# First FFN layer: three relus an item from ScalarE to VectorE, three roundings and all gatings to ScalarE

## The chip, the cores and the metric

The kernel runs on the 8 cores of one Trainium2 chip. Each core takes two of the sixteen sequences and works alone, with no traffic between cores. A time is the device time of the slowest core in microseconds (us); the time of a kernel is the median of its runs.

## The reference, cut to what matters

Six blocks follow each other, each behind a layer norm: the first layer's FFN, its attention, its FFN again; then the same three of a second layer. `x` has 16 x 256 tokens of 128 numbers, all float32. The change touches the first layer's FFN, which runs twice:

```python
def _mlp(x, w_fc, w_proj):
    return jnp.square(jax.nn.relu(x @ w_fc.T)) @ w_proj.T
probs = softmax(flat @ router_w.T)                # 8 experts
topk_p, topk_i = top_k(probs, 2)                  # weights of the best two, normed to sum 1
for e in range(8):
    out = out + _mlp(flat, w_fc[e], w_proj[e]) * combine[:, e:e + 1]
out = out + _mlp(flat, shared_fc, shared_proj)    # d_ff = 512 each
x = x + 0.5 * out
```

## The kernel before, in words

**Phases and items.** `PHASES = ("F0", "A0", "F0", "F1", "A1", "F1")`. F0 is the first layer's FFN, A0 its attention, F1 and A1 are the second layer's. Each phase handles two items, `(ph, 0)` and `(ph, 1)`, one sequence of 256 tokens each. The four F0 items are (0, 0), (0, 1), (2, 0) and (2, 1).

**Units.** An F0 item has nine MLPs of 512 hidden rows, that is 36 chunks of 128, taken as 18 units `c` of two chunks (NU0, L33). Units 0 and 1 are the shared MLP on the normed tokens, units 2 to 17 the eight experts in four pairs of four units each. Every expert is computed for every token: the token is multiplied by the square root of its gate first (zero where the expert isn't chosen), and relu and square make the gate's full weight of it.

**Precision.** A float32 operand of TensorE is split into a rounded high part (float32r) and the low rest; a product is three matmuls of 256 columns: high x high, high x low, low x high (`three`, L1278).

**One unit** goes through these steps, each by one engine and with a semaphore to the next:
- up (TensorE, L1355): six matmuls into PSUM bank `g % 3`, `g` being the running number of the unit; the bank must have been read by the relu of unit `g - 3`
- relu (ScalarE, `act_of`, L734): `r_f <- bank`, 128 x 512; a ring of four `r_f`
- square (ScalarE, `square_of`, L743): `h_f <- r_f`
- rounding (GpSimd, `parts_of_unit`, L605 to L614): `hhi <- h_f`
- rest (VectorE, `lo_of`, L1104): `hlo = h_f - hhi`
- down (TensorE, L1373): six matmuls into the item's accumulator, five units later (LAG = 5), so that TensorE alternates up(c) and down(c - 5).

**A pair of experts** needs gated tokens: `xe`, two tiles for each of the two experts, made from `xn` and `gate`. GpSimd makes those of the first expert (`gated_x`, L593 to L603, two operations 128 x 128, semaphore `xe_ready`), ScalarE those of the second (`gated_x`, L712 to L721, semaphore `xe_by_act`). They are due in units 1, 3 and 7 for pairs 1, 2, 3, and pair 0 of the next item in unit 15 (GATED_X, L205, `gated_at`, L229). TensorE turns them in units 0, 3, 6 and 10 (`turn_xe`, L1312), ScalarE rounds the result (`xe_hi_of`, L723, xehi), VectorE makes the rest (`xe_lo_of`, L1098, xelo) one unit later, and the ups of the pair, units 2, 6, 10 and 14, wait for xelo.

**Order.** Every engine works its own list in order; a wait holds all behind it. The lists of an F0 item are `f0_item` of ScalarE (L793), of VectorE (L1133) and of TensorE (L1445), and `ffn_item` of GpSimd (L619). In unit c ScalarE has: a weight piece's rounding if one is due, relu c, xehi if due, square c, gating if due, and `prepare` (L759: the accumulator copy of the item before at unit 4, the next item's xthi at 9, the exp or sigmoid of its gate at 12). VectorE has: the rest of a weight piece, `prepare` (L1110: in unit 5 the x add of the item before and the layer norm's statistics of the next, in 7 xn, in 9 xtlo, from 11 on the gate steps of GATE_DVE, L214), xelo if due, and lo of unit c - 1. TensorE turns xn in unit 9 (L1290) and runs the next item's router in unit 11 (L1301). GpSimd also makes rstd in unit 6 (L582) and the gate's square root in unit 13 (L587).

**Weights** come by DMA in pieces of 768 columns through four stage buffers; ScalarE (L791) or GpSimd (L580) rounds a piece, VectorE makes its rest (L939) and so frees the buffer, for which SP's queue waits. The first FFN's w0 comes during (0, 0), the attention's wqkv during (0, 1), the second layer's w1 during both items of phase 2; F1 starts when the last piece of w1 is split (L1494).

TAKES (L70) says for each unit which engine does which step, and `Made` (L93) turns that into semaphores and counts.

Of the kernel before, what the change touches and what calls it, by code (L numbers as in the profile page):

```python
# [12 lines left out]
ALU = mybir.AluOpType  # L13
ACT = mybir.ActivationFunctionType
# [10 lines left out]
BT = 2  # L25
# [10 lines left out]
PAIRS = E0 // 2  # L36
# [6 lines left out]
UPB = 3  # L43
# [3 lines left out]
RR = 4  # L47
# [8 lines left out]
PHASES = ("F0", "A0", "F0", "F1", "A1", "F1")  # L56
LAST = len(PHASES) - 1
POOL_LO = (6, 7, 9, 10, 11, 13, 14, 15)


def takes(kind, c):


    if kind == "F1":
        return dict(act="act", h="dve", hi="act", lo="pool" if c in POOL_LO else "dve")
    return dict(act="act", h="act", hi="pool", lo="dve")


# [140 lines left out]
A_ACTS = (20, 22)  # L209
# [19 lines left out]
def gated_at(it, c):  # L229

    jobs = [(it, q) for when, q in GATED_X if when == c and (q or it == 0)]
    return jobs + ([(1, 0)] if it == 0 and c == NU0 - 3 else [])
# [24 lines left out]
def build(nc, x_in, w0_in, router_in, wqkv_in, wout_in, w1_in, bias1_in, const_in, sel_in,  # L257
          wa1_in, bqk1_in, wo1_in, brow1_in, out):
    with ExitStack() as ctx:
        def sem(name):  # L260
            return ctx.enter_context(nc.semaphore(name))
# [32 lines left out]
        xn = place("xn", [P, 2, BT, D], F32)  # L294
# [19 lines left out]
        gate = place("gate", [P, 2, BT, E0], F32)  # L314
# [29 lines left out]
        r_f = place("r_f", [P, RR, 2 * N], F32, r)  # L344
# [3 lines left out]
        xe = place("xe", [P, 2, 2, BT, D], F32, region_e())  # L348
# [82 lines left out]


        up_done = Signal(sem("up_done"), **UNITS)
        act_made = Made("act", {"act": sem("act_by_act")})
        h_made = Made("h", {"act": sem("h_by_act"), "dve": sem("h_by_dve")})
        hi_made = Made("hi", {"act": sem("hi_by_act"), "pool": sem("hi_by_pool")})
        lo_made = Made("lo", {"dve": sem("lo_by_dve"), "pool": sem("lo_by_pool")})
        down_done = Signal(sem("down_done"), **UNITS)
        xe_ready = Signal(sem("xe_ready"), F0=PAIRS)
        xe_by_act = Signal(sem("xe_by_act"), F0=PAIRS)  # L440
        xe_turned = Signal(sem("xe_turned"), F0=PAIRS)
        xe_hi = Signal(sem("xe_hi"), F0=PAIRS)
# [28 lines left out]
        def slot(ph, it, c):  # L471

            return up_done.at(ph, it, c)
# [88 lines left out]
        def _(pool):  # L562
# [27 lines left out]
                nc.gpsimd.tensor_tensor(g_sq[:].rearrange("p t k -> p (t k)"), g_w[:].rearrange("p t k -> p (t k)"),  # L590
                                        phalf[:], ALU.pow).then_inc(gate_sqrt.sem, 1)

            def gated_x(ph, it, q):  # L593

                if q == 0:
                    pool.wait_ge(gate_dve.sem, gate_dve.at(ph, it, gate_dve.per["F0"]))

                if xe_turned.past(ph, it, q - 1):
                    pool.wait_ge(xe_turned.sem, xe_turned.at(ph, it, q - 1))
                for j in range(BT):  # L600
                    ins = nc.gpsimd.tensor_scalar(xe[:, q % 2, 0, j, :], xn[:, it, j, :],  # L601
                                                  gate[:, it, j, 2 * q:2 * q + 1], 1.0, ALU.mult, ALU.mult)
                ins.then_inc(xe_ready.sem, 1)  # L603

            def parts_of_unit(ph, it, c):  # L605

                g, n = slot(ph, it, c), width(ph, c)
# [11 lines left out]
            def ffn_item(ph, it):  # L619
                nxt = following(ph, it)  # L620
                for c in range(UNITS[PHASES[ph]]):
                    pieces_hi(ph, it, c)
                    if PHASES[ph] == "F0":
                        for item, q in gated_at(it, c):
                            gated_x(ph, item, q)
                    if c == 6 and (ph, it) == (3, 0):

                        pool.wait_ge(down_done.sem, down_done.at(ph, it, 0))
                        nc.gpsimd.memset(probs1[:, :, 128:192], 0.0).then_inc(probs_zeroed, 1)
                    if c == RSTD[PHASES[ph]] and nxt:  # L630
                        rstd_of(*nxt)
                    if c == GATE_SQRT.get(route_kind(ph, nxt)):
                        sqrt_of(*nxt)
                    if attention_behind(ph, it) is A1:
                        for name, i in A1.early_at(c - 1):
                            if name == "QK":
                                parts_of(ph + 1, 0, i)
                    parts_of_unit(ph, it, c)
# [44 lines left out]
        def _(act):  # L683
# [28 lines left out]
            def gated_x(ph, it, q):  # L712

                act.wait_ge(gate_dve.sem, gate_dve.at(ph, it, gate_dve.per["F0"]))

                if xe_turned.past(ph, it, q - 1):
                    act.wait_ge(xe_turned.sem, xe_turned.at(ph, it, q - 1))
                for j in range(BT):
                    ins = nc.scalar.activation(xe[:, q % 2, 1, j, :], xn[:, it, j, :], ACT.Identity,
                                               scale=gate[:, it, j, 2 * q + 1:2 * q + 2])  # L720
                ins.then_inc(xe_by_act.sem, 1)  # L721

            def xe_hi_of(ph, it, q):  # L723

                act.wait_ge(xe_turned.sem, xe_turned.at(ph, it, q + 1))

                if q >= 2:
                    act.wait_ge(up_done.sem, up_done.at(ph, it, SHU + PAIR_UNITS * (q - 1)))
                elif (ph, it) != (0, 0):
                    act.wait_ge(up_done.sem, up_done.at(ph, it, 0) - (1 - q) * PAIR_UNITS)  # L730
                nc.scalar.activation(xehi[:, q % 2, :, :].rearrange("p e n -> p (e n)"), bank[4 + q % 2][:],
                                     ACT.Copy).then_inc(xe_hi.sem, 1)
# [10 lines left out]
            def square_of(ph, it, c):  # L743
                g = slot(ph, it, c)
                act.wait_ge(*act_made.at(g))

                if g >= HR:
                    act.wait_ge(*lo_made.at(g - HR))
                nc.scalar.activation(h_f[:, g % HR, :], r_f[:, g % RR, :], ACT.Square).then_inc(h_made.by(g), 1)  # L749
# [43 lines left out]
            def f0_item(ph, it):  # L793
                for c in range(NU0):
                    pieces_hi(ph, it, c)
                    if ph == 0 or it or c >= len(A_ACTS):
                        act_of(ph, it, c, ACT.Relu)
                    if (ph, it, c) == (2, 0, 0):
                        gated_x(ph, it, 0)
                    if c in TURN_XE and (ph, it, c) != (0, 0, 0):  # L800
                        xe_hi_of(ph, it, TURN_XE[c])
                    square_of(ph, it, c)
                    if (ph, it, c) == (0, 0, 0):
                        gated_x(ph, it, 0)
                    if (ph, it, c) == (0, 0, 1):
                        xe_hi_of(ph, it, 0)
                    for item, q in gated_at(it, c):
                        if (ph, item, q) != (0, 0, 0) and (item, q) != (0, 0):
                            gated_x(ph, item, q)
                    prepare(ph, it, c)  # L810
                tail(ph, it)
# [118 lines left out]
        def _(dve):  # L930
# [167 lines left out]
            def xe_lo_of(ph, it, q):  # L1098
                dve.wait_ge(xe_hi.sem, xe_hi.at(ph, it, q + 1))
                nc.vector.tensor_tensor(xelo[:, q % 2, :, :].rearrange("p e n -> p (e n)"), bank[4 + q % 2][:],  # L1100
                                        xehi[:, q % 2, :, :].rearrange("p e n -> p (e n)").bitcast(F32),
                                        ALU.subtract).then_inc(xe_lo.sem, 1)
# [25 lines left out]
            def tail(ph, it):  # L1128
                nxt = following(ph, it)
                if nxt is None:  # L1130
                    x_add(ph, it, TAIL)

            def f0_item(ph, it):  # L1133
                for c in range(NU0):
                    pieces_lo(ph, it, c)
                    prepare(ph, it, c)
                    if c - 1 in TURN_XE:
                        xe_lo_of(ph, it, TURN_XE[c - 1])
                    if c >= 1:
                        lo_of(ph, it, c - 1)  # L1140
                lo_of(ph, it, NU0 - 1)
                tail(ph, it)

            def mult_of(ph, it, c):

# [131 lines left out]
        def _(pe):  # L1277
# [32 lines left out]
                mm.then_inc(logits.sem, 1)  # L1310

            def turn_xe(ph, it, q):  # L1312
                pe.wait_ge(xe_ready.sem, xe_ready.at(ph, it, q + 1))
                pe.wait_ge(xe_by_act.sem, xe_by_act.at(ph, it, q + 1))
                if q < 2 and it == 0 and ph:

                    if q == 0:
                        pe.wait_ge(ot_ready.sem, ot_ready.at(ph - 1, 2, -1))
                    else:
                        pe.wait_ge(x_added.sem, x_added.at(ph - 1, 1, 1))  # L1320

                if xe_lo.past(ph, it, q - 1):
                    pe.wait_ge(xe_lo.sem, xe_lo.at(ph, it, q - 1))
                for e in range(2):
                    for j in range(BT):
                        n = e * BT + j
                        mm = nc.tensor.transpose(bank[4 + q % 2][:, n * P:(n + 1) * P], xe[:, q % 2, e, j, :], ident)
                mm.then_inc(xe_turned.sem, 1)
# [450 lines left out]
```

## Time and profile before

| | us |
|---|---|
| median of 3 runs (lowest, highest) | 419.25 (418.89, 419.5) |
| profiled execution | 419.76 |
| its span, slowest core (all cores 413.4 to 418.0) | 418.0 |
| TensorE matmuls busy | 364.0 |
| VectorE busy | 298.2 |
| ScalarE busy | 294.8 |
| GpSimd busy | 210.3 |

The profile is that of the slowest core, core 1. The span runs from the first to the last instruction; 1.8 us of the execution lie around it. Busy time is the time in which an engine has work running. The durations of matmuls overlap, so a busy TensorE is not a TensorE at its peak. A releaser is the instruction whose semaphore ended a wait. An expression such as `hhi<-h_f` names what an instruction writes and reads. A row of the windows view has the stretch, its length, the busy us with the number of instructions of TensorE's matmuls (PE), its weight loads (PEld), VectorE (DVE), ScalarE (ACT) and GpSimd (POOL), or of the one engine asked for, then TensorE's granted clock as a share of full speed (PEclk), the DMA engines' busy share and GB/s.

### The profile page before, as it was taken

To read this page: it belongs to the slowest core of one execution; us is meant where nothing else is said; L and a number is where in the kernel's file an instruction comes from. 1 tells how busy PE (TensorE), PEld (TensorE's weight loads), DVE (VectorE), ACT (ScalarE), POOL (GpSimd) and SP (SyncE) were. 2 spreads that over 40 slices of the span, in tenths; PEclk is the share of its full clock that TensorE was granted. 3 is DMA by queue.
4 is the path that set the end of the run, shared out by engine and by line. 5 is a ranking of instruction groups with operands and counts; after the bars stand their busy time and mean duration, and the time that the engine had idled before them with its cause. 6 is when DMAs were issued, how large, how long until landed. Compare 5 with 4: busy or idle time off the path is not lost.

```text
span 418.0 us, 8626 instructions; the slowest of 8 cores (413.4 to 418.0 us)
## 1 busy us (share of the span) xinstructions
PE 364.0 (87%) x2868; PEld 320.9 (77%) x2868; DVE 298.2 (71%) x882; ACT 294.8 (71%) x708; POOL 210.3 (50%) x314
## 2 busy tenths in 40 slices
PE   2399889999999889887996998999799989798996
PEld 2298789986777569877996897989567657797995
DVE  4689879836566647986795878855768855868753
ACT  2588689767875549876894676666879965586772
POOL 2679578624444428875661255055558650134153
PEclk9999999999999999996998998999979999999999
DMA  7627402200000001212200100000000000000000
GB/s 170 182 78 196 127 0 77 78 0 2 2 2 2 2 1 41 66 49 75 72 26 0 28 2 0 2 0 2 2 2 2 0 2 2 0 2 0 14 2 13
DMA packets 7998, 13.80 MB, mean 33 GB/s; under 512 B 1329, under 2 KB 4274, under 8 KB 7954
## 3 DMA queue, kind: packets, MB, share of 16 engines
q1 hardware_dynamic: 7954, 13.26, 11.4%
q8 instruction: 23, 0.38, 0.4%
q14 instruction: 21, 0.17, 0.1%
HBM read 12.99 MB, written 0.26 MB: 32 GB/s over the span
## 4 chain that ended last, share of the span: by engine, by line
PE 50%; DVE 22%; issue 11%; POOL 9%; ACT 5%; DMA 2%; SPq 1%; DVEq 0%; POOLq 0%; ACTq 0%
PE bank L1280 11%; PE bank L1281 10%; PE bank L1282 10%; DVE hlo L1107 5%; PE bank L1616 4%; POOL hhi L614 4%; DVE h_f L1155 3%; PE bank L1639 3%; PE bank L1487 2%; PE bank L1605 2%; POOL xe L601 2%; PE bank L1582 2%; DMA stage<-in_w 2%; DVE xn L964 2%; PE bank L1607 2%
## 5 line engine op out<-in xcount | busy, mean ns | idle before, releaser
L741 ACT ACTIVATE r_f<-bank 128x512 f32<-128x512 f32 (+1 forms) x140 | 81.9, 585 | 19.9 <-PE bank L1282 18.8
L1107 DVE TENSOR_TENSOR hlo<-h_f,hhi 128x512 fp32r<-128x512 f32 (+1 forms) x108 | 84.5, 796 | 14.1 <-POOL hhi L614 12.1
L614 POOL TENSOR_SCALAR hhi<-h_f 128x512 fp32r<-128x512 f32 x72 | 60.6, 845 | 28.7 <-ACT h_f L749 27.6
L668 POOL TENSOR_SCALAR probs<-probs,rsums 128x128 f32<-128x128 f32 (+1 forms) x128 | 51.1, 412 | 44.0 <-DVE rsums L1198 43.8
L1155 DVE TENSOR_TENSOR h_f<-bank,r_f 128x512 f32<-128x512 f32 x64 | 43.9, 689 | 37.3 <-PE bank L1487 34.3
L617 POOL TENSOR_TENSOR hlo<-h_f,hhi 128x512 fp32r<-128x512 f32 x32 | 42.1, 1318 | 50.5 <-ACT hhi L757 50.5
L847 ACT ACTIVATE probs<-masked,negmax 128x128 f32<-128x128 f32 (+1 forms) x128 | 53.5, 421 | 19.1 <-DVE negmax L1184 18.6
L757 ACT ACTIVATE hhi<-h_f 128x512 fp32r<-128x512 f32 (+1 forms) x68 | 42.0, 618 | 34.8 <-DVE h_f L1155 33.9
L1184 DVE CUSTOM_DVE_ANT_0 masked<-bank,consts 128x128 f32<-128x128 f32 (+1 forms) x128 | 36.0, 319 | 34.8 <-PE bank L1607 34.3
L1280 PE MATMUL bank<-xehi,w0hi 128*128 128x256 f32 x128 | 39.4, 308 | 10.3 <-DVE xelo L1100 8.1
L749 ACT ACTIVATE h_f<-r_f 128x512 f32<-128x512 f32 x72 | 45.4, 632 | 2.3 <-DVE hlo L1107 0.6
L1280 PE MATMUL bank<-hhi,w0hi 128*128 128x256 f32 x144 | 42.9, 298 | 0.8 <-ACT acc_sb L695 0.8
L1280 PE MATMUL bank<-xthi,w1hi 128*128 128x256 f32 x132 | 39.6, 300 | 4.1 <-DVE w1lo L939 4.1
L1280 PE MATMUL bank<-hhi,w1hi 128*128 128x256 f32 x132 | 42.1, 319 | 0.8 <-ACT acc_sb L695 0.8
L1281 PE MATMUL bank<-hlo,w0hi 128*128 128x256 f32 x144 | 41.0, 285 | 0.0
L1282 PE MATMUL bank<-hhi,w0lo 128*128 128x256 f32 x144 | 41.0, 285 | 0.0
L1281 PE MATMUL bank<-xtlo,w1hi 128*128 128x256 f32 x132 | 38.2, 289 | 0.0
L1282 PE MATMUL bank<-xthi,w1lo 128*128 128x256 f32 x132 | 37.9, 287 | 0.0
L585 POOL TENSOR_TENSOR rstd<-var,nhalf 128x2 f32<-128x2 f32 x12 | 10.5, 877 | 53.2 <-DVE var L959 53.2
L1282 PE MATMUL bank<-xehi,w0lo 128*128 128x256 f32 x128 | 37.2, 291 | 0.0
L1281 PE MATMUL bank<-xelo,w0hi 128*128 128x256 f32 x128 | 37.2, 291 | 0.0
L1281 PE MATMUL bank<-hlo,w1hi 128*128 128x256 f32 x132 | 36.8, 279 | 0.0
(164 smaller groups left out, 1065.7 us busy)
## 6 DMA issues: line engine op xcount, KB each, us to landing
stage<-in_w SPq DMA_DIRECT2D x23, 384.0 KB, 3.3
stage<-in_wqkv SPq DMA_DIRECT2D x4, 384.0 KB, 4.3
wout<-in_wout SPq DMA_DIRECT2D x1, 512.0 KB, 6.4
sel<-in_sel SPq DMA_DIRECT2D x1, 384.0 KB, 7.6
stage<-in_wa SPq DMA_DIRECT2D x1, 384.0 KB, 3.1
x<-in_x SPq DMA_DIRECT2D x2, 128.0 KB, 5.1
wo<-in_wo SPq DMA_DIRECT2D x1, 256.0 KB
out<-x SPq DMA_DIRECT2D x2, 128.0 KB, 2.3
```

Source lines behind the costliest of these rows:

```text
L614: nc.gpsimd.tensor_scalar(hi, h, 1.0, 1.0, ALU.mult, ALU.mult).then_inc(hi_made.by(g), 1)
L617: nc.gpsimd.tensor_tensor(lo, h, hi.bitcast(F32), ALU.subtract).then_inc(lo_made.by(g), 1)
L668: ins = nc.gpsimd.tensor_scalar(p, p, rsums[:, u % PR, t:t + 1], 1.0, ALU.mult, ALU.mult)
L741: nc.scalar.activation(r_f[:, g % RR, 0:n], bank[g % UPB][:, 0:n], func).then_inc(act_made.by(g), 1)
L749: nc.scalar.activation(h_f[:, g % HR, :], r_f[:, g % RR, :], ACT.Square).then_inc(h_made.by(g), 1)
L757: nc.scalar.activation(hhi[:, g % RING, 0:n], h_f[:, g % HR, 0:n], ACT.Copy).then_inc(hi_made.by(g), 1)
L847: ins = nc.scalar.activation(dst, src, ACT.Exp, bias=negmax[:, u % PR, t:t + 1], scale=-1.0, accum_out=sums[:, u % PR, t:t + 1])
L1107: nc.vector.tensor_tensor(hlo[:, g % RING, 0:n], h_f[:, g % HR, 0:n], hhi[:, g % RING, 0:n].bitcast(F32), ALU.subtract).then_inc(lo_made.b ...
L1155: ins = nc.vector.tensor_tensor(h, bank[gate_bank(ph, it, c)][:], r, ALU.mult)
L1280: nc.tensor.matmul(o, whi, vhi, start=start, stop=False)
L1281: nc.tensor.matmul(o, whi, vlo, start=False, stop=False)
L1282: return nc.tensor.matmul(o, wlo, vhi, start=False, stop=stop)
```

## The change

In units 5, 10 and 15 of every F0 item VectorE makes the relu, directly from the bank, in its step for unit c ahead of lo(c - 1); ScalarE leaves that relu out and rounds h itself (`hi_of`, L751) one unit later, ahead of square c + 1 there; GpSimd leaves that rounding out. GpSimd's gating goes away with its semaphore: ScalarE gates both experts of a pair, four operations where it had two, and TensorE's turning waits for `xe_by_act` alone. Results are the same numbers.

```diff
+RELU_BY_DVE = (5, 10, 15)
 def takes(kind, c):
...
+    if c in RELU_BY_DVE:
+        return dict(act="dve", h="act", hi="act", lo="dve")
     return dict(act="act", h="act", hi="pool", lo="dve")
...
-        act_made = Made("act", {"act": sem("act_by_act")})
+        act_made = Made("act", {"act": sem("act_by_act"), "dve": sem("act_by_dve")})
...
-            def gated_x(ph, it, q):
-                if q == 0:
-                    pool.wait_ge(gate_dve.sem, gate_dve.at(ph, it, gate_dve.per["F0"]))
-                if xe_turned.past(ph, it, q - 1):
-                    pool.wait_ge(xe_turned.sem, xe_turned.at(ph, it, q - 1))
-                for j in range(BT):
-                    ins = nc.gpsimd.tensor_scalar(xe[:, q % 2, 0, j, :], xn[:, it, j, :],
-                                                  gate[:, it, j, 2 * q:2 * q + 1], 1.0, ALU.mult, ALU.mult)
-                ins.then_inc(xe_ready.sem, 1)
...
-                for j in range(BT):
-                    ins = nc.scalar.activation(xe[:, q % 2, 1, j, :], xn[:, it, j, :], ACT.Identity,
-                                               scale=gate[:, it, j, 2 * q + 1:2 * q + 2])
+                for e in range(2):
+                    for j in range(BT):
+                        ins = nc.scalar.activation(xe[:, q % 2, e, j, :], xn[:, it, j, :], ACT.Identity,
+                                                   scale=gate[:, it, j, 2 * q + e:2 * q + e + 1])
                 ins.then_inc(xe_by_act.sem, 1)
...
             def f0_item(ph, it):
                 for c in range(NU0):
                     pieces_hi(ph, it, c)
-                    if ph == 0 or it or c >= len(A_ACTS):
+                    if c not in RELU_BY_DVE and (ph == 0 or it or c >= len(A_ACTS)):
                         act_of(ph, it, c, ACT.Relu)
...
+                    if c - 1 in RELU_BY_DVE:
+                        hi_of(ph, it, c - 1)
                     square_of(ph, it, c)
...
                         xe_lo_of(ph, it, TURN_XE[c - 1])
+                    if c in RELU_BY_DVE:
+                        relu_of(ph, it, c)
                     if c >= 1:
                         lo_of(ph, it, c - 1)
...
+            def relu_of(ph, it, c):
+                g = slot(ph, it, c)
+                dve.wait_ge(up_done.sem, up_done.at(ph, it, c + 1))
+                dve.wait_ge(*h_made.at(g - RR))
+                nc.vector.tensor_scalar(r_f[:, g % RR, :], bank[g % UPB][:], 0.0, None, ALU.max).then_inc(act_made.by(g), 1)
...
             def turn_xe(ph, it, q):
-                pe.wait_ge(xe_ready.sem, xe_ready.at(ph, it, q + 1))
                 pe.wait_ge(xe_by_act.sem, xe_by_act.at(ph, it, q + 1))
```

## Rows read from the trace of the kernel before

**Rows 1.** Part 4 of the page: the chain that ended last, by line.
```profile
PE bank L1280 11%; PE bank L1281 10%; PE bank L1282 10%; DVE hlo L1107 5%; PE bank L1616 4%; POOL hhi L614 4%; DVE h_f L1155 3%; PE bank L1639 3%; PE bank L1487 2%; PE bank L1605 2%; POOL xe L601 2%; PE bank L1582 2%; DMA stage<-in_w 2%; DVE xn L964 2%; PE bank L1607 2%
```

**Rows 2.** Windows of items C, D, A, B: busy us (instructions) of each engine.
```profile
156.98:190.84 33.86, 27.63 (x221) 26.09 (x221) 28.94 (x58) 27.93 (x56) 28.47 (x35) 0.98 0.19 60
190.84:223.21 32.37, 27.94 (x212) 27.56 (x212) 26.74 (x54) 26.58 (x47) 18.63 (x24) 0.91 0.15 44
20.37:54.76 34.39, 30.29 (x221) 28.66 (x221) 30.82 (x61) 26.68 (x52) 25.79 (x31) 1.00 0.44 124
54.76:86.44 31.68, 31.16 (x259) 30.85 (x260) 24.08 (x34) 25.05 (x47) 21.80 (x28) 1.00 0.17 51
```

**Rows 3.** Waits, 150 to 224 us: total us, times, longest.
```profile
POOL hhi L614 <- ACT h_f L749: 19.4, 16, 5.0
```

**Rows 4.** By tile (min/median/max ns); last, by line, 150 to 190 us.
```profile
L614 POOL TENSOR_SCALAR hhi<-h_f x72: 610/768/1431, 17.7 to 220.8; 128x512 fp32r<-128x512 f32 x72
L757 ACT ACTIVATE hhi<-h_f x68: 403/631/635, 227.3 to 410.6; 128x512 fp32r<-128x512 f32 x64, 128x256 fp32r<-128x256 f32 x4
...
L719 ACT ACTIVATE xe<-xn,gate x32: 385/390/405, 15.5 to 204.6; 128x128 f32<-128x128 f32 x32
L601 POOL TENSOR_SCALAR xe<-xn,gate x32: 363/367/1790, 15.6 to 204.1; 128x128 f32<-128x128 f32 x32
...
L1100 DVE TENSOR_TENSOR xelo<-bank,xehi x16: 672/678/692, 19.5 to 211.8; 128x512 fp32r<-128x512 f32 x16
...
L1107 DVE TENSOR_TENSOR hlo<-h_f,hhi 128x512 fp32r<-128x512 f32 x18 | 15.1, 857 | 3.8 <-POOL hhi L614 3.8
```

**Rows 5.** Timeline, ScalarE (ACT), D: start us, us, instruction [idle before].
```profile
196.95 0.68 ACT L719 ACTIVATE xe<-xn,gate 128x128 f32<-128x128 f32 x2
...
198.89 0.37 ACT L695 ACTIVATE acc_sb<-bank 128x256 f32<-128x256 f32 x1
...
201.31 0.60 ACT L741 ACTIVATE r_f<-bank 128x512 f32<-128x512 f32 x1 [0.91 <-PE bank L1282]
...
207.95 0.37 ACT L687 ACTIVATE xthi<-bank 128x256 fp32r<-128x256 f32 x1
```

**Rows 6.** Timeline of VectorE (DVE) in D.
```profile
200.60 0.42 DVE L979 SCALAR_TENSOR_TENSOR x<-bank,x 128x256 f32<-128x256 f32 x1 [1.25 <-PE bank L1344]
...
201.87 0.17 DVE L959 TENSOR_SCALAR var<-mv 128x2 f32<-128x2 f32 x1
...
204.14 0.68 DVE L1100 TENSOR_TENSOR xelo<-bank,xehi 128x512 fp32r<-128x512 f32 x1
...
208.35 0.42 DVE L970 TENSOR_TENSOR xtlo<-bank,xthi 128x256 fp32r<-128x256 f32 x1 [0.79 <-ACT xthi L687]
...
211.81 0.67 DVE L1100 TENSOR_TENSOR xelo<-bank,xehi 128x512 fp32r<-128x512 f32 x1
```

**Rows 7.** Timeline of TensorE (PE) in D.
```profile
199.40 0.36 PE L1280 MATMUL bank<-hhi,w0hi 128*128 128x256 f32 x1 [0.30 <-ACT acc_sb L695]
...
206.64 0.36 PE L1280 MATMUL bank<-xehi,w0hi 128*128 128x256 f32 x1
...
210.00 0.22 PE L1308 MATMUL bank<-router,xthi 128*128 128x128 f32 x1
...
223.21 0.39 PE L1280 MATMUL bank<-xthi,w1hi 128*128 128x256 f32 x1 [4.13 <-DVE w1lo L939]
```

**Rows 8.** Timeline of ScalarE, then TensorE, where C passes into D.
```profile
183.26 0.69 ACT L719 ACTIVATE xe<-xn,gate 128x128 f32<-128x128 f32 x2 [2.29 <-DVE gate L1037]
...
190.84 0.58 PE L1280 MATMUL bank<-xehi,w0hi 128*128 128x256 f32 x1 [3.06 <-DVE xelo L1100]
```

**Rows 9.** Timeline of GpSimd (POOL) at the start of A.
```profile
15.56 2.14 POOL L601 TENSOR_SCALAR xe<-xn,gate 128x128 f32<-128x128 f32 x2 [0.73 <-DVE gate L1037]
```

**Rows 10.** Windows of TensorE, as rows 2, behind the wait before 190.84.
```profile
190.80:197.60 6.80, 6.76 (x35) 0.57 0.20 58
197.60:204.00 6.40, 6.10 (x52) 1.00 0.21 64
```

More of the change, by code:

```diff
@@ L438, in build @@
         down_done = Signal(sem("down_done"), **UNITS)
-        xe_ready = Signal(sem("xe_ready"), F0=PAIRS)
         xe_by_act = Signal(sem("xe_by_act"), F0=PAIRS)
@@ L622, in ffn_item @@
                     pieces_hi(ph, it, c)
-                    if PHASES[ph] == "F0":
-                        for item, q in gated_at(it, c):
-                            gated_x(ph, item, q)
                     if c == 6 and (ph, it) == (3, 0):
```

## The prediction, made before the result was known

> **What bounds the kernel now.** I read the chain of waits first. It runs mostly through TensorE, but it also names VectorE's hlo, GpSimd's hhi and GpSimd's xe [rows 1]. These belong to the first layer's FFN, so I looked at its four items by window. I call them A, B (the first FFN phase) and C, D (the second one). Each takes 31.7 to 34.4 us for the same 18 units [rows 2]. B is full: TensorE is busy 31.16 of 31.68 us. A, C and D are not: TensorE idles 4 to 6 us in each, while VectorE, ScalarE and GpSimd are each busy 19 to 31 us. In the waits of the second FFN phase GpSimd stands first: it waits 19.4 us for ScalarE's square [rows 3]. So GpSimd has room, while ScalarE and VectorE run one long in-order queue each. In D between 196.95 and 208 us ScalarE's longest idle spell is 0.91 us [rows 5].
>
> **What is moved, and its prices** [rows 4, 5]. Per item:
> - GpSimd loses three roundings hhi (0.77 us median, 0.61 alone) and eight gates xe (0.37 each): up to 5.3 us of its queue.
> - ScalarE loses three relus (0.60), gains three roundings (0.63) and eight gates (0.39; two more add 0.68 to its queue, as a pair takes now). Its net is 4 x 0.68 + 0.1 = 2.8 us more.
> - VectorE gains three relus from a bank. The trace has no such operation. Nearest row: the subtract from a bank of the same 512 columns, 0.68, which has one operand more and so is the upper end; ScalarE's relu of the same bank, 0.60, is the lower one. I take 0.65, near the row of the same engine, so 2.0 us an item. VectorE also gets some back. Its hlo has the size of that subtract, but in 40 us around C 18 of them had a mean of 0.86: beside GpSimd's work they are slower, 0.18 each, 3.2 us in all, and the w1 pieces as well. A third of GpSimd's work goes, so about 1 to 1.6 us an item return. VectorE's load hardly changes.
>
> The Trainium skill ("SBUF — State Buffer", section "SBUF: two separate sides") says that GpSimd and a VectorE operation with two SBUF inputs take one port pair in turns, and that the other blocks. By it each rounding taken from GpSimd could give VectorE back up to its 0.61 us, which pays for the relu; the rows give about 0.4. That would favour the change, and I weigh it as a rival below.
>
> **The order is what costs.** VectorE reaches relu c late: in its step it comes behind the statistics, xn, the gate steps and xelo. It waits for up_done and for the square four units back; lo of unit c-1 is queued behind it. ScalarE's square c waits for it in order, and behind that stand relu c+1, xehi and the rounding of c. VectorE's next lo then waits for that rounding, with xn, xtlo and xelo behind. I walk D, putting the durations of its own rows one after another [rows 5 to 7]. One operation follows another on ScalarE after 0.53 (after a square), 0.63 (square after its relu) or 0.49 (xehi after a relu), as they do in its rows now.
> 1. Gates of pair 2 take four operations at 196.95 instead of two. Relu 4 and the copy of the accumulator slide from 198.89 to 199.45. TensorE's first down waits for just that copy at 199.40: **+0.55**.
> 2. The x add follows (200.60 becomes 201.15), and the last statistics (201.87) end at 202.6. Only now relu 5: to 203.25. ScalarE sat idle until its relu 6 at 201.31; now square 5 starts at 203.3, relu 6 at 203.85, xehi at 204.35, rounding 5 at 204.85 to 205.45. VectorE would be ready for lo 5 at 203.85 and stands 1.6 us. Then lo 5, xn (1.0) and xelo (204.14 becomes 207.0 to 207.7). TensorE's unit 10, at 206.64 now, starts at 207.7: **+0.5** more, 1.05 in all.
> 3. On ScalarE square 6, relu 7, square 7, four gates, relu 8, square 8, a w1 piece, relu 9 and square 9 put xthi from 207.95 to 211.5, and VectorE's xtlo from 208.35 to 211.9. The router's matmuls, at 210.00 now, wait until 212.3: **+1.25** more, 2.3.
> 4. Unit 14's xelo is next. VectorE has lo 8, relu 10, lo 9, a w1 piece and three gate steps ahead of xelo for pair 3: 211.81 becomes 216.0. TensorE needs it for unit 14: **+1.1** more, 3.4. From there to the last w1lo, for which TensorE waits until 223.21, VectorE had no pause and has none now. Relu 15 adds 0.65 and the lost GpSimd work returns some 0.4 to 0.8, so I add nothing. D: **+3.4**, and up to +5 if nothing is returned.
>
> B is D without gate steps behind: points 1, 2 and 3, **+2.2** (0.6, 0.5 and 1.1, the last at unit 14's xelo instead of the router).
> C has neither x add nor accumulator copy at unit 5, but the same chain: its statistics also stand ahead of relu 5, and its ScalarE was full already. Rounding 5 comes late for xn and xelo, **+1.1**; xthi, xtlo and the router **+1.1**. At its end the gates of D's pair 0 are the issue. They start at 183.26 [rows 8]. Now lo 13, relu 15 and square 15 (0.65, 0.65, 0.6) stand ahead of four gates (1.4) instead of two (0.7), and rounding 15 behind them. Only part arrives at xelo (TensorE's 190.84), as GpSimd's own gates and roundings no longer delay VectorE: **+0.4**. C: +2.6.
> A gains at the start: GpSimd's two gates take 2.14 us from 15.56 [rows 9], ScalarE's four take 1.4 from the same moment: **-0.75**. Then +1.1 and +1.1 as in C. At its end it has more slack to lose than C (VectorE is less late there), **+1.2**. A: +2.65.
> Sum: 2.65 + 2.2 + 2.6 + 3.4 = **+10.8 us**. The profiled execution took 419.76 (span 418.0 and 1.8 around it), so it gives 430.6; the median of the runs is 0.5 lower, so **430.0**. What lies behind (both attentions and the second layer) is unchanged and only starts later. No DMA is moved; SP's queue waits for w_lo, by whose lateness pieces come later too, which is in the walk.
>
> **Rivals.**
> *GpSimd's relief wins (faster).* For it: hhi and xe are in the chain of waits, the start gains 0.75, and VectorE gets back up to 1.6 us an item. In B the work is hidden. Sum: 0.75 and 0.75 each in A, C and D: -3.0, so **416.3**. It decides if rounding 5 is done before VectorE has finished lo 4, which is 1.6 us sooner than in point 2. Against it: GpSimd waits for ScalarE, not the other way. Chance 0.15.
> *Hidden (no change).* TensorE is at most five units behind, and only downs use that slack; if the late values all fell into it, there would be 419.3. Against it: xn, xtlo and xelo have no such slack. Chance 0.06.
> *Only ScalarE's queue counts.* If the relus on VectorE come in time, what stays is the 0.6 at the accumulator's copy in B and D, and half of the 2.8 us of load in C and D: +1.2 + 2.8 = +4, **423.3**. Chance 0.22.
> *The clock falls once more.* After TensorE's wait of 3.06 us before 190.84 [rows 8] its granted clock was 0.57 over 6.8 us, mostly the lower of its two levels (1.2 and 2.4 GHz): 35 matmuls, where 52 ran in 6.4 us right after [rows 10]. At 52 in 6.4 the 35 take 4.3, so one such stretch costs 2.5 us. The Trainium skill ("TensorE: Matmul & The Clock Gate", Part 1) has the clock at half rate after idleness; the trace agrees. With a longer wait at the end of A this comes on top of the walk: **432.5**. Chance 0.2. The walk itself: 0.37.
>
> **How the numbers follow.** The walk is the likeliest, 430.0. Its own bounds: -4 if small waits overlap that I put in series, +1.6 (D) and +2.5 (clock) upwards, so 426 to 434. The range leaves out about half of the faster rival below and the walk with everything against it above: 418.0 to 434.5. A measurement of this kernel can tell about 0.2%, 0.8 us, from no change. Faster 0.15, within 0.06, slower 0.79.
>
> **What would show it.** In the profile after: ScalarE idle before square 5 with VectorE's relu as releaser, some 1.5 to 3 us an item; VectorE waiting for ScalarE's hhi; xelo and xtlo late for TensorE in units 10 to 14; GpSimd below 185 us busy; the wait for the last w1lo longer than 4.1 us. I am wrong if VectorE's relus start within 0.5 us of up_done, or if TensorE's idle time in C and D shrinks.

## The result, and the profile after

The median of four runs is **435.6 us** (434.0, 434.68, 436.51, 447.25) against 419.38 for the kernel before on the same chip. The run of 447.25 was a disturbed one (the median of the other three is 434.68) and stands outside the ratio: **1.0368**, 95% interval 1.034 to 1.0395, some 15.4 us. The forecast was 430.0, with a range to 434.5: the side was right, the size was not. The profiled execution took 436.51 with a span of 434.7 (core 5).

Parts 1 and 4 of the page after: busy time of each engine, and the chain that ended last.
```profile
PE 367.1 (84%) x2868; PEld 321.7 (74%) x2868; DVE 299.7 (69%) x894; ACT 300.7 (69%) x740; POOL 172.1 (40%) x270
...
PE 40%; DVE 23%; issue 16%; ACT 11%; POOL 5%; DMA 2%; SPq 0%; ACTq 0%; DVEq 0%; POOLq 0%
```
GpSimd lost 38 us of busy time, VectorE gained 1.5 and ScalarE 5.9. No engine is fuller than before in a way that could cost 15 us. The time must be in waits, and the waits of the page after say where (us in total, times, longest):
```profile
ACT h_f L737 <- DVE r_f L1141: 32.8, 12, 4.8
DVE hlo L1097 <- ACT hhi L745: 15.0, 12, 2.3
...
PE bank L1279 <- DVE r_f L1141: 5.0, 5, 2.4
```
Twelve times, once for each relu moved, ScalarE stands before its square until VectorE has made the relu: 2.7 us each. Then VectorE stands 1.25 us each for ScalarE's rounding. In the last row TensorE waits to write a bank that VectorE's relu has not read yet. None of the three existed before.

One such place, unit 5 of D: first ScalarE, then VectorE, from their timelines.
```profile
211.56 0.37 ACT L682 ACTIVATE acc_sb<-bank 128x256 f32<-128x256 f32 x1
215.34 0.63 ACT L737 ACTIVATE h_f<-r_f 128x512 f32<-128x512 f32 x1 [3.42 <-DVE r_f L1141]
215.88 0.58 ACT L729 ACTIVATE r_f<-bank 128x512 f32<-128x512 f32 x1
216.36 0.59 ACT L719 ACTIVATE xehi<-bank 128x512 fp32r<-128x512 f32 x1
216.84 0.63 ACT L745 ACTIVATE hhi<-h_f 128x512 fp32r<-128x512 f32 x1
```
```profile
213.27 0.42 DVE L969 SCALAR_TENSOR_TENSOR x<-bank,x 128x256 f32<-128x256 f32 x1 [1.64 <-PE bank L1342]
...
214.54 0.17 DVE L949 TENSOR_SCALAR var<-mv 128x2 f32<-128x2 f32 x1
214.62 0.69 DVE L1141 TENSOR_SCALAR r_f<-bank 128x512 f32<-128x512 f32 x1
215.22 0.68 DVE L1097 TENSOR_TENSOR hlo<-h_f,hhi 128x512 fp32r<-128x512 f32 x1
217.50 0.69 DVE L1097 TENSOR_TENSOR hlo<-h_f,hhi 128x512 fp32r<-128x512 f32 x1 [1.59 <-ACT hhi L745]
...
218.94 0.68 DVE L1090 TENSOR_TENSOR xelo<-bank,xehi 128x512 fp32r<-128x512 f32 x1
```
The bank of unit 5 was full at 210.49. VectorE's relu ran at 214.62, behind the x add (which itself waits until TensorE has turned the accumulator of the item before, L1342) and the statistics. The relu took 0.69, 0.1 from ScalarE's 0.60: its price is not the matter. ScalarE idled 3.42 us before the square; for the last 1.4 of them the bank of unit 6 was full (213.95), and relu 6, xehi and the rounding stood behind the square. The rounding came at 216.84, and VectorE's lo 5 had to wait for it.

What TensorE then waits for, from its timeline (core 5), from the end of A to the end of D:
```profile
53.11 0.36 PE L1279 MATMUL bank<-xthi,w0hi 128*128 128x256 f32 x1 [0.73 <-DVE r_f L1141]
...
59.60 0.39 PE L1279 MATMUL bank<-xehi,w0hi 128*128 128x256 f32 x1 [1.96 <-DVE xelo L1090]
...
67.69 0.36 PE L1279 MATMUL bank<-hhi,w0hi 128*128 128x256 f32 x1 [0.88 <-ACT acc_sb L682]
...
92.92 0.39 PE L1279 MATMUL bank<-xthi,wqkv_hi 128*128 128x256 f32 x1 [1.75 <-ACT qk L850]
...
197.22 0.55 PE L1279 MATMUL bank<-xthi,w0hi 128*128 128x256 f32 x1 [2.43 <-DVE r_f L1141]
...
204.84 0.39 PE L1279 MATMUL bank<-xehi,w0hi 128*128 128x256 f32 x1 [2.33 <-DVE xelo L1090]
212.06 0.36 PE L1279 MATMUL bank<-hhi,w0hi 128*128 128x256 f32 x1 [1.57 <-ACT acc_sb L682]
224.12 0.33 PE L1307 MATMUL bank<-router,xthi 128*128 128x128 f32 x1 [0.99 <-DVE xtlo L960]
228.43 0.39 PE L1279 MATMUL bank<-xehi,w0hi 128*128 128x256 f32 x1 [0.76 <-DVE xelo L1090]
240.35 0.58 PE L1279 MATMUL bank<-xthi,w1hi 128*128 128x256 f32 x1 [6.00 <-DVE w1lo L929]
```
Two kinds here are ones that the forecast did not have. At 53.11 and 197.22 the next item's first up waits for **VectorE's relu 15**, which has not yet freed its bank. At 92.92 the attention's matmuls wait for ScalarE's copies of q and k, which stand behind the delayed squares. On each of the eight cores TensorE waits 5.0 to 5.1 us in five waits for a bank that a relu of VectorE holds (on core 5, 3.2 us of them for relu 15) and 1.5 to 1.8 us for q and k; the kernel before has neither.

**Where the time lies.** An item's length is read from TensorE's timeline as the time from the first matmul of its unit 2 to the same of the next item (B: to its last down; D: to the start of F1). Rest is the second layer, from there to the end. Each is the median over the 8 cores of the profiled execution. The changed F0 items account for the loss: A +3.9, B +4.8, C +3.9, D +4.0, together 16.6. The first attention did not change (70.5). Unit 2 of A starts at 20.6 where it started at 20.2, a difference that is smaller than the spread over the cores (19.6 to 20.4 before, 19.8 to 21.4 after). The rest came out 2.0 shorter.

| us | A | B | C | D | sum | rest | ratio to before |
|---|---|---|---|---|---|---|---|
| before | 34.3 | 31.7 | 33.9 | 31.5 | 131.4 | 193.5 | 1 |
| after | 38.2 | 36.5 | 37.8 | 35.5 | 148.0 | 191.4 | 1.0368 |
| gates only | 34.5 | 32.5 | 32.5 | 32.2 | 131.7 | 192.5 | 1.0008 |
| relu and rounding only | 38.3 | 35.2 | 36.1 | 34.4 | 144.0 | 192.2 | 1.0277 |
| relu first in its step | 35.6 | 35.2 | 35.5 | 32.9 | 139.2 | 190.8 | 1.0097 |
| square a unit later | 35.3 | 35.5 | 35.6 | 34.0 | 140.4 | 193.0 | 1.0186 |
| both mends | 35.0 | 34.2 | 34.3 | 33.8 | 137.3 | 192.8 | 1.0126 |
| rounding on GpSimd | 36.7 | 35.3 | 35.5 | 34.5 | 142.0 | 192.9 | 1.0249 |
| unit 5 only | 35.2 | 33.9 | 34.7 | 34.0 | 137.8 | 192.5 | 1.0118 |
| unit 15 only | 36.3 | 34.1 | 34.8 | 32.6 | 137.8 | 191.6 | 1.0123 |
| both mends, units 5 and 10 | 34.5 | 32.9 | 33.2 | 32.9 | 133.5 | 191.2 | 1.0032 |
| both mends, unit 3 | 35.1 | 32.7 | 32.6 | 32.2 | 132.6 | 192.0 | 1.0061 |
| gates in C only | 34.4 | 31.7 | 32.6 | 30.5 | 129.2 | 194.0 | 0.9958 |

The rest is the same work in every row and still varies by 3 us. Core by core its length goes with TensorE's granted clock there: in the kernel after, 190.8 to 192.0 us on the five cores at 0.97, 193.3 to 194.4 on the three at 0.95 or 0.96. So an item sum is worth no more than some 2 us of the whole; the ratios carry the verdicts.

### The profile page after: what moved, and what is told of

It is laid out like the page before. It is cut to its first block, busy times and chain, and to the rows that moved or that the text cites. A ratio compares the mean times of both kernels' runs of the same rounds, so it can differ in the third digit from the quotient of the medians.

```text
span 434.7 us, 8619 instructions; the slowest of 8 cores (429.2 to 434.7 us)
## 1 busy us (share of the span) xinstructions
PE 367.1 (84%) x2868; PEld 321.7 (74%) x2868; DVE 299.7 (69%) x894; ACT 300.7 (69%) x740; POOL 172.1 (40%) x270
## 4 chain that ended last, share of the span: by engine, by line
PE 40%; DVE 23%; issue 16%; ACT 11%; POOL 5%; DMA 2%; SPq 0%; ACTq 0%; DVEq 0%; POOLq 0%
PE bank L1279 8%; PE bank L1280 7%; PE bank L1281 7%; DVE hlo L1097 5%; PE bank L1614 4%; DVE h_f L1154 3%; ACT r_f L729 3%; PE bank L1637 3%; POOL hhi L604 3%; PE bank L1485 2%; ACT xe L707 2%; DMA stage<-in_w 2%; PE bank L1603 2%; PE bank L1580 2%; ACT h_f L737 2%
## 5 line engine op out<-in xcount | busy, mean ns | idle before, releaser
L1097 DVE TENSOR_TENSOR hlo<-h_f,hhi 128x512 fp32r<-128x512 f32 (+1 forms) x108 | 80.6, 750 | 25.9 <-ACT hhi L745 15.0
L729 ACT ACTIVATE r_f<-bank 128x512 f32<-128x512 f32 (+1 forms) x128 | 74.4, 582 | 8.5 <-PE bank L1281 8.5
L604 POOL TENSOR_SCALAR hhi<-h_f 128x512 fp32r<-128x512 f32 x60 | 41.7, 698 | 90.4 <-ACT h_f L737 89.0
L745 ACT ACTIVATE hhi<-h_f 128x512 fp32r<-128x512 f32 (+1 forms) x80 | 49.5, 619 | 34.8 <-DVE h_f L1154 33.8
L737 ACT ACTIVATE h_f<-r_f 128x512 f32<-128x512 f32 x72 | 45.2, 630 | 34.1 <-DVE r_f L1141 32.8
L1183 DVE CUSTOM_DVE_ANT_0 masked<-bank,consts 128x128 f32<-128x128 f32 (+1 forms) x128 | 36.0, 318 | 33.3 <-PE bank L1605 32.9
L1279 PEld LDWEIGHTS bank<-xehi,w0hi 128*128 128x128 f32 x128 | 25.3, 197 | 18.0 <-DVE xelo L1090 10.4
L1280 PE MATMUL bank<-xtlo,w1hi 128*128 128x256 f32 x132 | 38.3, 290 | 0.0
L1281 PE MATMUL bank<-hhi,w1lo 128*128 128x256 f32 x132 | 36.8, 279 | 0.0
```

The costliest lines, as they stand in the source:

```text
L604: nc.gpsimd.tensor_scalar(hi, h, 1.0, 1.0, ALU.mult, ALU.mult).then_inc(hi_made.by(g), 1)
L729: nc.scalar.activation(r_f[:, g % RR, 0:n], bank[g % UPB][:, 0:n], func).then_inc(act_made.by(g), 1)
L745: nc.scalar.activation(hhi[:, g % RING, 0:n], h_f[:, g % HR, 0:n], ACT.Copy).then_inc(hi_made.by(g), 1)
L1097: nc.vector.tensor_tensor(hlo[:, g % RING, 0:n], h_f[:, g % HR, 0:n], hhi[:, g % RING, 0:n].bitcast(F32), ALU.subtract).then_inc(lo_made.b ...
L1279: nc.tensor.matmul(o, whi, vhi, start=start, stop=False)
L1280: nc.tensor.matmul(o, whi, vlo, start=False, stop=False)
```

## The experiments

**1. The gates alone.** The changed kernel with an empty list of units: ScalarE has all eight added gate operations an item and no rounding, GpSimd has all roundings.
```diff
-RELU_BY_DVE = (5, 10, 15)
+RELU_BY_DVE = ()
```


> Only the gatings move to ScalarE; relus and roundings stay as they were. If ScalarE's longer queue is the cause (its load theory), this alone gives half or more of the loss: 427 to 430 us. If the order is the cause (VectorE's late relu blocks ScalarE's square, the late rounding blocks VectorE), this part is small: 421 to 423.5 us, mostly the accumulator copy in the second item of each phase (0.6 us each) and the gates' hand-over at the end of C. The start gains nothing, as GpSimd's next weight piece then collides with VectorE's gate steps.

Measured: ratio **1.0008** (0.999 to 1.0026), no difference: 419.72, below both bands. C is 1.3 us shorter, B 0.9 and D 0.7 longer. As a whole the added gates on ScalarE cost nothing by themselves; their losses in B and D are paid for by the gain in C.

**2. Relu and rounding alone.** The kernel before with the three units, GpSimd keeping its gates (`xe_ready` stays).
```diff
+RELU_BY_DVE = (5, 10, 15)
...
+    if c in RELU_BY_DVE:
+        return dict(act="dve", h="act", hi="act", lo="dve")
...
```


> Only the three relus an item move to VectorE and their roundings to ScalarE; GpSimd keeps its gates. Order theory: 429 to 433 us, with ScalarE idle some 3 us before each square of units 5, 10 and 15. Load theory: ScalarE's load is hardly changed by this part (three relus out, three roundings in), so within 2 us of the kernel before, 419 to 421.5 us.

Measured: **1.0277** (1.0235 to 1.0318), +11.6 us, in the band of the order theory (431.68). With 0.0008 for the gates, 0.0083 (3.5 us) of the 1.0368 belongs to the two together.

**3. Relu first.** VectorE's relu ahead of the piece, the statistics, the gate steps and xelo of its unit.
```diff
 for c in range(NU0):
+                    if c in RELU_BY_DVE:
+                        relu_of(ph, it, c)
...
-                    if c in RELU_BY_DVE:
-                        relu_of(ph, it, c)
```


> The whole change, but VectorE makes the relu first in its step, ahead of the weight piece, the x add, the statistics and the gate steps. Order theory: unit 5 loses its wait of 3 to 4 us in each item, units 10 and 15 lose only a weight piece or nothing, as VectorE is behind as a whole: 428 to 432 us against 435.6. Load theory: 434.5 to 436.

Measured: **1.0097** (1.0063 to 1.0131). A reordering that removes no work gives back 11.4 of 15.4 us. At 423.56 that is more than the order theory had expected (428 to 432), and far from the load theory.

**4. Square later.** Relu c stays late; ScalarE makes square c one unit later, behind relu c + 1, so that less stands behind the wait.
```diff
                     if c - 1 in RELU_BY_DVE:
+                        square_of(ph, it, c - 1)
                         hi_of(ph, it, c - 1)
-                    square_of(ph, it, c)
+                    if c not in RELU_BY_DVE:
+                        square_of(ph, it, c)
```


> The whole change, but ScalarE makes the square of a unit whose relu is VectorE's one unit later, behind its relu of the next unit, so that it no longer stands still for VectorE. Order theory: the relus, gates and transposes behind come in time; 425 to 431 us. Load theory: the same work in the same queue, 434.5 to 436.

Measured: **1.0186** (1.015 to 1.0222), 7.6 us back, in the band of the order theory (427.8).

**5. Both mends.**

The edits of experiments 3 and 4 together:
```diff
+                    if c in RELU_BY_DVE:
+                        relu_of(ph, it, c)
...
+                        square_of(ph, it, c - 1)
                         hi_of(ph, it, c - 1)
...
```


> Both mends of the order together: VectorE's relu first in its step, ScalarE's square of that unit behind the next relu. If the loss is all of order, nothing is left but the net work: 419 to 421 us, and better than either mend alone (423.6 and 427.8). If moved work costs by itself, it stays at 422.5 or more.

Measured: **1.0126** (1.0101 to 1.0151), 424.15. That is in the band of "moved work costs by itself" (422.5 or more), so these two mends do not show that the whole loss is one of order; experiments 9 and 10 go on from here. The mends do not add; with relu first alone the kernel is at least as fast. The waits for the moved relu and rounding, with relu first, and then with both mends:
```profile
ACT h_f L737 <- DVE r_f L1141: 20.7, 10, 4.8
...
DVE hlo L1097 <- ACT hhi L745: 8.8, 9, 2.3
```
```profile
DVE hlo L1099 <- ACT hhi L745: 7.3, 8, 1.2
ACT h_f L737 <- DVE r_f L1143: 6.4, 5, 2.2
```
The square's wait fell from 32.8 to 20.7 to 6.4 us, and the time did not follow the last step. So the square's wait is not a cost in proportion to its length; what it delays is. TensorE, with both mends, where C passes into D:
```profile
188.08 0.36 PE L1281 MATMUL bank<-xthi,w0hi 128*128 128x256 f32 x1 [2.18 <-DVE r_f L1143]
194.63 0.58 PE L1281 MATMUL bank<-xehi,w0hi 128*128 128x256 f32 x1 [3.03 <-DVE xelo L1092]
```
Still the bank that VectorE's relu 15 holds. Relu first took the lag away at unit 5 and hardly at unit 15. In the change, relu 5 of D started 4.1 us after the end of its up and relu 15 of C 5.1 us after; with relu first these are 0.0 to 0.2 and 5.1, with both mends 0.0 to 0.3 and 4.9 to 5.0.

**6. Rounding stays on GpSimd**, relu and gates as in the change.
```diff
-        return dict(act="dve", h="act", hi="act", lo="dve")
+        return dict(act="dve", h="act", hi="pool", lo="dve")
...
-                    if c - 1 in RELU_BY_DVE:
-                        hi_of(ph, it, c - 1)
```


> The whole change, but the rounding of the three units stays on GpSimd, so that VectorE's next lo waits no longer for ScalarE's queue. If the second half of the loop (VectorE waiting for ScalarE's rounding) carries the loss: 424 to 428 us. If the first half does (ScalarE's square waiting for VectorE's relu): 431 to 435.

Measured: **1.0249** (1.0226 to 1.0272). At 429.74 this lies between the two bands: both halves of the loop count. The rounding in ScalarE's list costs 0.0119, 5.0 us: GpSimd, which waits 72.2 us in all for ScalarE's squares in this run, has the time, while on ScalarE the rounding stands behind relu c + 1 and xehi.

**7 and 8. Unit 5 only, unit 15 only** (the edit of 7; 8 has `(15,)`).
```diff
-RELU_BY_DVE = (5, 10, 15)
+RELU_BY_DVE = (5,)
```


> Only unit 5's relu on VectorE, where x add and statistics stand ahead of it; units 10 and 15 as before. My walk of unit 5 gave 0.5 us an item at unit 10 and 1.1 more through xthi: 2 to 2.5 us an item at most, 425 to 429 us, half or more of the loss, as the mend that took this wait away returned most. If the three places count alike, 424 to 426.

> Only unit 15's relu on VectorE. What it can hold up are the next item's gates on ScalarE, the bank for the next item's unit 0 and, at the end of B, the attention's copies: 1 us in A, B and C and little in D, 421.5 to 424 us. If all depends on unit 5, 419.5 to 420.5.

Measured: **1.0118** (1.0098 to 1.0138) and **1.0123** (1.01 to 1.0145), +4.9 and +5.2 us. The places count alike; unit 5 had been expected to bring half or more of the loss, and unit 15 lies just above its band. That leaves some 5.3 us of the 15.4 for unit 10 and what the three do together.

**9. Both mends without unit 15.**
```diff
-RELU_BY_DVE = (5, 10, 15)
+RELU_BY_DVE = (5, 10)
```


> The kernel with both mends (relu first in VectorE's step, square one unit later), which took 424.15, and the split only in units 5 and 10 of each item. If what is left over is the last unit's late release of the bank and the square that the next item's end steps then find in their way: the entry of the next item (the wait of its first up-projection for VectorE's relu) is gone, time 421 to 422.3. If each moved unit costs its own share (4.5 us over 12 units): 422.6. If unit 10 carries the residue: 423.5 to 424.3.

Measured: **1.0032** (1.0014 to 1.005), 419.94. Against both mends (1.0126) unit 15 alone was 0.0094, 3.9 us, more than any of the three expectations had. TensorE where C passes into D:
```profile
186.23 0.66 PE L1327 MATMUL bank<-consts,xe 128*128 128x128 f32 x4 [1.86 <-ACT xe L707]
191.22 0.58 PE L1281 MATMUL bank<-xehi,w0hi 128*128 128x256 f32 x1 [1.19 <-DVE xelo L1092]
```
The wait of 2.18 us for the bank is gone and xelo's fell from 3.03 to 1.19, with a wait of 1.86 for the gates in between. No core's TensorE waits for a bank held by VectorE's relu any more (2.9 to 3.1 us with both mends), and behind B none waits for the copies of q and k (1.0): with the order mended, both kinds that the forecast did not have came from unit 15.

**10. Both mends, unit 3 only**, a place with no accumulator copy and no end step of the item before beside it.
```diff
-RELU_BY_DVE = (5, 10, 15)
+RELU_BY_DVE = (3,)
```


> Both mends and the split in one unit alone, unit 3 of each item, a place where no end step of the item before and no half's accumulator copy stands beside it. Theory (what costs is that VectorE is behind where it is asked for the relu): 418.5 to 420.5. Rival (the moved work costs by itself, with the gates on ScalarE, wherever it stands): 421.5 or more.

Measured: **1.0061** (1.0037 to 1.0085), 420.78 where before has 418.73. By the time this is neither theory's band; as a ratio it is 421.8 on the scale of 419.25, just inside the rival's. The four items together are 0.9 longer than with the gates alone, 0.6 of it in A, but the profiled execution is the fastest of the four (418.89), so the items show less than the ratio does. A relu in a place without end steps is cheap, but I can't call it free, and two units (experiment 9) did not cost more than this one. What sets this remainder of 1 to 2 us stays open.

**11. A version that is faster.** The first experiment had a gain in C and losses in B and D. The kernel before, with ScalarE making both experts' gated copies in C and in D's pair 0 only (GpSimd leaves these out, and TensorE's turning waits for GpSimd only where GpSimd makes them):
```diff
+def BOTH_BY_ACT(ph, it, q):
+    return ph == 2 and (it == 0 or q == 0)
...
...
-                for j in range(BT):
+                for e in (range(2) if BOTH_BY_ACT(ph, it, q) else (1,)):
+                    for j in range(BT):
...
```


> The kernel before, with ScalarE making both experts' gated copies in item C (all pairs) and in item D's first pair alone; GpSimd makes them elsewhere as before, relu and rounding as before. In the run with the gates alone, item C came 1.3 us shorter and items B and D 0.9 and 0.7 us longer. If the gain and the losses are each item's own: C 32.5 to 33.2, B and D as before (31.5 to 34.4), time 418.0 to 418.8. Rival: what C gains is handed on to D as lag (D's loss there was C's gain given back): C 32.5 and D 32.2, sum of both unchanged within 0.5, time 419.0 to 419.8.

Measured: **0.9958** (0.9942 to 0.9974), 417.26 against 418.73 on that chip: faster than both kernels. Its windows of C and D (columns as in [rows 2]):
```profile
157.00:189.91 32.91, 27.20 (x221) 25.99 (x221) 27.63 (x59) 29.80 (x64) 19.70 (x25) 1.00 0.21 61
189.91:220.40 30.49, 25.32 (x213) 24.94 (x213) 26.83 (x54) 26.73 (x49) 20.58 (x26) 0.98 0.17 46
```
C fell by 1.3 us on the median core as expected. D fell by 1.0 as well, which neither theory had; the rival, by which D gives C's gain back, is out. In the row above, TensorE's granted clock in D is 0.98, and 0.91 before [rows 2]; the wait ahead of D is 2.20 instead of 3.06 [rows 8]. D's length goes with the clock core by core: the five cores at 0.97 to 0.99 took 30.3 to 30.5 us, the three at 0.93 or 0.94 took 31.5, as the median core before. So what D gained is a shorter stretch at the lower of the two levels (1.2 and 2.4 GHz) on five of eight cores. That the shorter wait ahead of D causes it is not shown: the three other cores had the same wait, and so had all cores of experiment 1, at 0.92 to 0.95 in D.

## Why the prediction was right in kind and short in size

**The order is what costs: right.** ScalarE idle before the square with VectorE's relu as releaser, VectorE waiting for ScalarE's hhi, GpSimd below 185 us busy (172.1), and the wait for the last w1lo above 4.1 (6.00) are all there. (GpSimd lost 9.5 us an item, where the prices had at most 5.3: its gates had taken 599 ns on the mean and not 367, and the roundings that it keeps take 698 where all had 845.) Point 2 of the walk through D said that VectorE would stand 1.6 us for lo 5; it stood 1.59. The relu was priced 0.65 and took 0.68. The mend of order alone (experiment 3) gave back three quarters of the loss.

**The rivals.** *Hidden* and *GpSimd's relief wins* fell. VectorE did get time back: its hlo has a mean of 750 ns where it had 796, over 108 of them, 5 us, but in front of a wait. *Only ScalarE's queue counts* fell as an account of the whole: with most of its 2.8 us of load put there alone, the time did not change (experiment 1). Its 0.6 at the accumulator's copy is there, B and D were 0.9 and 0.7 longer in that run, but C was 1.3 shorter.

*The clock falls once more* came true on half of the cores. The mean clock of the slowest core was 0.971 before and is 0.969 after, so over the whole it does not show. But the wait at the end of A is longer (1.96 us, 1.15 before), and behind it four of the eight cores, the slowest one among them, ran the first 8 us of B at a granted clock of 0.79. Before, all eight had 1.00 there. After, core 0 and core 5:
```profile
58.85:66.85 8.00, 6.63 (x55) 6.46 (x55) 4.76 (x6) 6.83 (x17) 4.38 (x7) 1.00 0.00 0
59.60:67.60 8.00, 7.21 (x46) 7.00 (x46) 4.94 (x6) 7.06 (x17) 3.00 (x6) 0.79 0.00 0
```
B is 1.0 to 2.7 us longer on these four cores than on the other four, where the forecast had put 2.5 on such a stretch. The other four had the same wait and kept the full clock, so the wait alone does not decide it. In D it went the other way: all cores opened D at 0.62 to 0.82 before (first 8 us), and at 1.00 after. D's low stretch at its start is gone, and its length is 35.5 us on every core, at 0.94 as at 0.99. C's last 8 us were at 0.79 on four cores, and C is 37.8 us on all eight. So the low stretches lie elsewhere now, in A, C and D a core that had one is at most 0.5 us longer than the others, and over the whole they add nothing that shows. D and the rest on core 5:
```profile
204.84:240.35 35.51, 26.09 (x212) 25.05 (x212) 27.49 (x57) 26.71 (x53) 11.74 (x17) 0.97 0.14 40
240.35:434.70 194.35, 176.03 (x1394) 153.70 (x1394) 135.22 (x408) 133.56 (x325) 78.91 (x113) 0.95 0.02 4
```

**The terms.** The sum was +10.8, of it +11.6 behind the start, and the F0 items gave +16.6.
- *Start, -0.75: measured no gain.* The two GpSimd gates did go, and TensorE's first turn of gated tokens came no sooner (17.9 on the median core, 17.6 before). The last section has the reason.
- *A, +3.4 behind the start: measured +3.9.* Near; up(13) waited 1.08 for VectorE's relu 10 at 41.91, which the walk lacked.
- *B, +2.2: measured +4.8. This is the step that failed most.* "B is D without gate steps behind: points 1, 2 and 3" treated B as if its end had nothing to lose. It has the attention's prelude: square 15 of B waited 2.96 us at 89.08, the copies of q and k stand behind it in ScalarE's list (from 92.29), and TensorE waited 1.75 for them. The accumulator's copy, forecast at 0.6, is a wait of 0.88. Part of B's 4.8 is the clock: on the four cores that kept 1.00 it is 4.2.
- *C, +2.6: measured +3.9.* At the end I put the issue at the gates and so at xelo, +0.4. The relu of unit 15 came 5.1 us after its up, and the first up of D waited 2.43 us for the bank. The walk asked who reads `r_f` and never who waits for the bank. Experiments 8 and 9 show unit 15, over all four items, at 5.2 us as in the change and 3.9 once the order is mended; experiment 9 shows the wait of 2.18 go with it.
- *D, +3.4: measured +4.0, within its bound of +5.* Point 1 gave 0.55 for the accumulator's copy: TensorE waited 1.57 where it had waited 0.30 [rows 7], so 1.3. The rows I walked along were taken while TensorE ran at the lower level [rows 10], 8.56 us from unit 2 to that point (190.84 to 199.40); after, it came there in 7.22 and stood. Point 2 gave 0.5 at unit 10, and no wait shows there (219.68). Points 3 and 4 gave 1.25 and 1.1, and the two waits are 0.99 and 0.76. The end gave 0 and has 1.9 (6.00 against 4.13).
- *What lies behind, unchanged: the second layer was 2.0 shorter* on the median core. It is the same instructions; its length moved between 190.8 and 194.0 over all kernels and within one execution it goes with the granted clock, as said below the table. What sets the clock there was not tested.

So the mechanism (a late relu blocks ScalarE, the late rounding blocks VectorE) held, and the failed step is the price of lateness at an item's end: a relu given to an engine that is behind frees its bank late, and B's end was taken as empty. The walk priced both at nothing; on the slowest core TensorE's waits for relu 15's bank (0.73 and 2.43) and for q and k (1.75) came to 4.9 us, next to the 5.0 by which the items exceeded the sum. That the two figures are so close is partly luck: other terms were off both ways. The bound of 434.5 was short because its surcharges were D's remainder and the clock; none stood for an unlisted consumer.

## What to carry to other kernels

When a step moves to an engine whose list is already behind, its price is not the duration but the lag of that list at that point, and it is paid by everyone who waits on the step: the reader of its output, the writer of its input buffer, and whatever stands behind them in order, up to the next stage's first step. List those consumers for each moved instruction, at each item's end above all, before adding anything up. And a change that is neutral as a whole can hold a gain in one stage and its loss in others: split by stage and keep the part that pays (here 0.42%).

## What the runs showed of the hardware that was not expected

GpSimd freed of its gates did not idle at the start: its rounding of h and its next piece of weights ran at once, beside VectorE's small gate steps. The same two steps before, and then the timeline after, all engines:
```profile
14.86 0.18 DVE L1033 TENSOR_TENSOR g_m<-g_m,g_sq 128x16 f32<-128x16 f32 x1
15.07 0.17 DVE L1035 TENSOR_TENSOR g_m<-g_m,g_sq 128x16 f32<-128x16 f32 x1
```
```profile
15.74 0.62 POOL L604 TENSOR_SCALAR hhi<-h_f 128x512 fp32r<-128x512 f32 x1
15.79 0.59 DVE L1023 TENSOR_TENSOR g_m<-g_m,g_sq 128x16 f32<-128x16 f32 x1
16.32 0.83 POOL L582 TENSOR_SCALAR w0hi<-stage 128x768 fp32r<-128x768 f32 x1
16.41 0.76 DVE L1025 TENSOR_TENSOR g_m<-g_m,g_sq 128x16 f32<-128x16 f32 x1
17.20 0.17 DVE L1027 TENSOR_TENSOR gate<-g_m 128x16 f32<-128x16 f32 x1
17.30 1.82 DVE L929 TENSOR_TENSOR w0lo<-stage,w0hi 128x768 fp32r<-128x768 f32 x2
17.41 1.28 ACT L707 ACTIVATE xe<-xn,gate 128x128 f32<-128x128 f32 x4 [3.87 <-DVE gate L1027]
```
Two steps of 16 columns took 0.59 and 0.76 us beside GpSimd's rounding of h and its 768-column piece, and a third one of the same size 0.17 once the piece had ended. That is 1.0 us later for the gate, more than the 0.75 that the shorter gating was to bring. The Trainium skill ("SBUF — State Buffer", section "SBUF: two separate sides") has the two engines take one port pair in turns; the rows agree with it, and the point is that even a tiny VectorE step then waits about as long as the GpSimd operation beside it lasts.
